# ScalarE instead of VectorE copies transposed shifts and results out of the maximum buffers

## The edit

ScalarE takes over the copies of the kinds "turn" and "attT" out of the maximum buffers. ScalarE's program now follows the same list as TensorE's, so that each copy stands at its place between the exponentials. The release of a buffer is counted in two semaphores, one for each engine, and TensorE waits for both counts. The model that makes the list books the two kinds on ScalarE, which changes the list itself.

```diff
--- before.py
+++ after.py
@@ -99,8 +99,10 @@
         if norms and norms[0][0] <= pe or (k == len(base) and s == NST):
             _, kind, x = norms.pop(0)
             pe = max(pe, free[b] + lat) + (.9 if kind == "out" else .4)
-            dve = max(dve, pe + lat) + {"norm": .5, "attT": .6, "out": 2.5}[kind]
-            free[b] = dve
+            if kind == "attT":
+                act = free[b] = max(act, pe + lat + .1) + .6
+            else:
+                dve = free[b] = max(dve, pe + lat) + {"norm": .5, "out": 2.5}[kind]
             out.append(("rot", len(rot)))
             rot.append((kind, x))
             if kind == "norm":
@@ -109,7 +111,7 @@
                 if normed[Q] == NG:
                     norms.append((dve + 4, "attT", Q))
             elif kind == "attT":
-                norms.append((dve + 4, "out", x))
+                norms.append((act + 4, "out", x))
             continue
         t_step = max(pe, ready[UNIT[s]], exp_done[half] + lat) if s < NST and ready[UNIT[s]] < 1e8 else 1e9
         t_max = 1e9
@@ -129,9 +131,9 @@
                 last_max[UNITS.index(x[:2])] = dve
             else:
                 pe += .22
-                dve = max(dve, pe + lat) + .6
-                ready[x] = dve + 2.4
-            free[b] = dve
+                act = max(act, pe + lat + .1) + .6
+                ready[x] = act + 2.4
+            free[b] = dve if kind == "max" else act
             out.append(("rot", len(rot)))
             rot.append((kind, x))
             k += 1
@@ -160,6 +162,8 @@
 
 ORDER, ROT, _ = schedule()
 NROT = len(ROT)
+ON_ACT = ("turn", "attT")
+FREED = {who: [sum((x[0] in ON_ACT) == who for x in ROT[:k]) for k in range(NROT + 1)] for who in (False, True)}
 ATTT_AT = {x: k for k, (kind, x) in enumerate(ROT) if kind == "attT"}
 NORM_AT = {x: k for k, (kind, x) in enumerate(ROT) if kind == "norm"}
 
@@ -810,7 +814,15 @@
         shift_set = [s_(f"shift_set{u}") for u in range(4)]
         (av_done, av_free, max_final, hi_split, mx_ready, mx_free, shift_split, shift_row) = (s_(n) for n in (
             "av_done", "av_free", "max_final", "hi_split", "mx_ready", "mx_free", "shift_split", "shift_row"))
-        rec_ready = s_("rec_ready")
+        rec_ready, act_free = s_("rec_ready"), s_("act_free")
+        FB, AB = L * FREED[False][NROT], L * FREED[True][NROT]
+
+        def wait_freed(eng, k):
+            if FREED[False][k]:
+                eng.wait_ge(mx_free, FB + FREED[False][k])
+            if FREED[True][k]:
+                eng.wait_ge(act_free, AB + FREED[True][k])
+
         RB, SB, UB = L * NROT, L * NST, L * NU
         GB = L * NG // 2
 
@@ -878,7 +890,8 @@
                 def rotate(k):
                     kind, x = ROT[k]
                     buf = mxb[k % MXBUF]
-                    pe.wait_ge(mx_free, RB + k + 1)
+                    if k >= MXBUF:
+                        wait_freed(pe, k - MXBUF + 1)
                     if kind == "max":
                         gg, Q, j, qb, c = x
                         p, w = gg % 2, max_width(x)
@@ -903,13 +916,13 @@
                             mm = pe.transpose(buf[:].bitcast(BF)[0:2 * GH, qb * P:(qb + 1) * P], nsh[:, x % 4, qb, :], m.identb[:])
                         mm.then_inc(mx_ready, 1)
                     elif kind == "attT":
-                        pe.wait_ge(mx_free, RB + max(NORM_AT[u] for u in range(NU) if UNITS[u][1] == x) + 1 + MXBUF)
+                        wait_freed(pe, max(NORM_AT[u] for u in range(NU) if UNITS[u][1] == x) + 1)
                         for qb in range(TPC):
                             mm = pe.transpose(buf[:, qb * P:(qb + 1) * P], att[:, x * TPC + qb].rearrange("p h d -> p (h d)"),
                                               m.consts[:, C_ID:C_ID + P])
                         mm.then_inc(mx_ready, 1)
                     elif kind == "out":
-                        pe.wait_ge(mx_free, RB + ATTT_AT[x] + 1 + MXBUF)
+                        wait_freed(pe, ATTT_AT[x] + 1)
                         for qb in range(TPC):
                             mm = pe.matmul(buf[:, qb * P:(qb + 1) * P], attT[:, qb * P:(qb + 1) * P], m.wo[L], start=True, stop=True)
                         mm.then_inc(mx_ready, 1)
@@ -969,22 +982,38 @@
                         act.wait_ge(mx_ready, RB + NORM_AT[u - 2] + 1)
                     act.copy(avs[:, u % 2, :], avb[:]).then_inc(av_free, 1)
 
-                for s, (g, Q, kb) in enumerate(STEPS):
-                    off = step_off(s)
-                    act.wait_ge(av_done, SB + s + 1)
-                    for half in range(2):
+                for item in ORDER:
+                    if item[0] == "rot" and ROT[item[1]][0] in ON_ACT:
+                        kind, x = ROT[item[1]]
+                        buf = mxb[item[1] % MXBUF]
+                        act.wait_ge(mx_ready, RB + item[1] + 1)
+                        if kind == "attT":
+                            act.copy(attT[:], buf[:]).then_inc(act_free, 1)
+                            continue
+                        if x >= 4:
+                            act.wait_ge(shift_set[x % 4], 16 * (L * (NU // 4) + x // 4))
+                        act.copy(shrow[:, x % 4, :], buf[:].bitcast(BF)[0:2 * GH, 0:CH]).then_inc(shift_row, 1)
+                        act.wait_ge(shift_row, UB + x + 1)
+                        act.sem_inc(act_free, 1)
+                    elif item[0] == "scores":
+                        _, s, half = item
+                        off = step_off(s)
+                        if half == 0:
+                            act.wait_ge(av_done, SB + s + 1)
                         act.wait_ge(st_ready[half], SB + s + 1)
                         act.activation(probs[:, s % 2, 2 * half:2 * half + 2, off:CH], st[half][:, :, off:CH], ACT.Exp,
                                        scale=SCALE).then_inc(exp_done[half], 1)
-                    if kb == 0 and s:
-                        evacuate(UNIT[s] - 1)
-                evacuate(NU - 1)
+                        if half == 1 and STEPS[s][2] == 0 and s:
+                            evacuate(UNIT[s] - 1)
+                        if half == 1 and s == NST - 1:
+                            evacuate(NU - 1)
+
 
             @block.vector
             def _(v):
-                if L == 0:
-                    v.sem_inc(mx_free, MXBUF)
                 for k, (kind, x) in enumerate(ROT):
+                    if kind in ON_ACT:
+                        continue
                     buf = mxb[k % MXBUF]
                     v.wait_ge(mx_ready, RB + k + 1)
                     if kind == "max":
@@ -998,25 +1027,17 @@
                                                          ALU.add, ALU.max, dst)
                         ins.then_inc(mx_free, 1)
                         if (j, qb, c) == (GH - 1, TPC - 1, Q):
-                            v.wait_ge(mx_free, RB + k + 1 + MXBUF)
+                            v.wait_ge(mx_free, FB + FREED[False][k + 1])
                             v.tensor_reduce(mx[:, u % 4, :], mxp[:, u % 4, :, 0:Q + 1], AX.X, ALU.max, negate=True).then_inc(max_final, 1)
                             v.wait_ge(max_final, UB + u + 1)
                             ns = nsh[:, u % 4].rearrange("p q (j s) -> p (q j) s", s=2)
                             v.tensor_copy(ns[:, :, 0], mx[:, u % 4, :]).then_inc(hi_split, 1)
                             v.wait_ge(hi_split, UB + u + 1)
                             v.tensor_tensor(ns[:, :, 1], mx[:, u % 4, :], ns[:, :, 0], ALU.subtract).then_inc(shift_split, 1)
-                    elif kind == "turn":
-                        if x >= 4:
-                            v.wait_ge(shift_set[x % 4], 16 * (L * (NU // 4) + x // 4))
-                        v.tensor_copy(shrow[:, x % 4, :], buf[:].bitcast(BF)[0:2 * GH, 0:CH]).then_inc(shift_row, 1)
-                        v.wait_ge(shift_row, UB + x + 1)
-                        v.sem_inc(mx_free, 1)
-                    elif kind == "attT":
-                        v.tensor_copy(attT[:], buf[:]).then_inc(mx_free, 1)
                     elif kind == "out":
                         xs = m.x[:, x * TPC:(x + 1) * TPC].rearrange("p b d -> p (b d)")
                         v.tensor_tensor(xs, xs, buf[:], ALU.add).then_inc(mx_free, 1)
-                        v.wait_ge(mx_free, RB + k + 1 + MXBUF)
+                        v.wait_ge(mx_free, FB + FREED[False][k + 1])
                         ln.stats(v, x)
                     else:
                         g, Q = UNITS[x]
```

## What the kernel has to compute

```python
h = layernorm(x) * (1 + ca) + sa
q, k = apply_rope(heads(h @ W_q)), apply_rope(heads(lat(h) @ W_uk))   # layer 0: latent keys and values; layer 1: per-head q, k, v
scores = jnp.einsum('bhqd,bhkd->bhqk', q, k) / jnp.sqrt(8)            # 16 heads of 8, T = 2048
attn = softmax(where(causal, scores, -inf))
x = x + ga * (einsum('bhqk,bhkd->bqhd', attn, v).reshape(b, t, 128) @ W_o)
h = layernorm(x) * (1 + cb) + sb
x = x + gb * ffn(h)          # 8 experts, top 2; layer 1 with a shared expert
```

## The kernel as it stood

| | |
|---|---|
| time, median of 3 runs | 1407.61 us (1405.33 to 1408.94) |
| profiled execution, its own time | 1402.41 us |
| its span | 1400.5 us |
| PE busy | 1158.2 us (83%) |
| VectorE (DVE) busy | 933.0 us (67%) |
| ScalarE (ACT) busy | 695.2 us (50%) |
| 100 to 150 us: PE, DVE, ACT busy; granted clock | 45.91, 43.30, 25.54 of 50 us; 0.92 |
| 250 to 300 us | 48.76, 43.91, 33.85 of 50 us; 1.00 |
| 450 to 500 us | 49.24, 35.59, 35.40 of 50 us; 1.00 |

### One profiled run, no edit

How to read it: one execution, slowest core, us unless ns; L and a number is a source line. 1 busy time by engine, 2 the same in 40 slices (tenths; PEclk the granted TensorE clock), 3 DMA queues, 4 the chain that set the end, 5 groups by cost and what they waited for, 6 DMA issues and landing times. The chain is left out here.

```text
span 1400.5 us, 39448 instructions
## 1 busy us (share of the span) xinstructions
PE 1158.2 (83%) x16562; PEld 582.6 (42%) x16563; DVE 933.0 (67%) x2570; ACT 695.2 (50%) x928; POOL 234.7 (17%) x340
## 2 busy tenths in 40 slices
PE   6788999999999983098468999999899997648993
PEld 4433434443344533066223334434344444326662
DVE  5888989897888823001558998989798853413443
ACT  4334656666666662043434547666567674202331
POOL 2530000102000002635121000201100000352442
PEclk9679999999999995589679999999999997779997
DMA  3540002403020000121353201411300000011113
GB/s 135 158 79 18 18 18 41 83 19 73 18 80 5 5 2 16 49 73 42 102 145 55 67 14 55 63 32 26 52 3 4 6 3 2 25 37 35 47 49 107
DMA packets 43493, 65.16 MB, mean 47 GB/s; under 512 B 6816, under 2 KB 34624, under 8 KB 42128
## 3 DMA queue, kind: packets, MB, share of 16 engines
q1 hardware_dynamic: 35904, 38.75, 9.6%
q0 software_dynamic: 7424, 24.00, 8.3%
HBM read 45.42 MB, written 18.92 MB: 46 GB/s over the span
## 5 line engine op out<-in xcount | busy, mean ns | idle before, releaser
L977 ACT ACTIVATE probs_at<-st 128x1024 f32<-128x1024 f32 (+3 forms) x640 | 545.2, 897 | 323.4 <-PE st L930 220.9
L995 DVE TENSOR_REDUCE mxp_at<-mx 128x1 f32<-128x512 f32 x768 | 497.3, 685 | 68.1 <-PE mx L897 66.8
L897 PE MATMUL mx<-ks,qs 128*32 128x512 bf16 (+3 forms) x5120 | 392.3, 368 | 39.1 <-DVE mxp_at L995 11.6
L930 PE MATMUL st<-qs,ks 128*32 128x512 bf16 (+3 forms) x5120 | 363.6, 355 | 12.5 <-DMA qs<-shrow_at 9.2
L948 PE MATMUL av<-probs_at,vs 128*32 128x512 f32 (+3 forms) x2560 | 290.9, 530 | 0.3
L897 PEld LDWEIGHTS mx<-ks,qs 128*32 128x32 bf16 x5120 | 136.9, 97 | 343.9 <-DVE mxp_at L995 141.2
L997 DVE CUSTOM_DVE_ANT_0 junk_at<-mx,maskN 128x384 f32<-128x384 f32 (+3 forms) x512 | 241.0, 485 | 40.5 <-PE mx L897 37.6
L930 PEld LDWEIGHTS st<-qs,ks 128*32 128x32 bf16 x5120 | 133.8, 98 | 100.0 <-ACT probs_at L977 23.4
L1212 POOL DMA_INDIRECT perm<-rows,pos x64 | 62.2, 972 | 441.0 <-SPq L1321 214.8
L934 PE MATMUL st<-maskTb,identb 128*32 128x128 bf16 x2048 | 103.6, 220 | 0.0
L948 PEld LDWEIGHTS av<-probs_at,vs 128*32 128x32 f32 x2560 | 69.7, 111 | 48.0 <-issue 6.1
(11 more groups left out here) (245 smaller groups left out, 1027.9 us busy)
## 6 DMA issues: line engine op xcount, KB each, us to landing
qs<-q_parts POOLq DMA_DIRECT2D x54, 128.0 KB, 5.8
ks<-k_parts POOLq DMA_DIRECT2D x18, 384.0 KB, 6.7
weights<-in_w_dram SPq DMA_DIRECT2D x16, 256.0 KB, 3.3
perm<-in_pad_dram SPq DMA_DIRECT2D x1, 2600.0 KB, 10.7
rows_f<-perm SPq DMA_DIRECT2D x39, 65.0 KB
rows_f<-perm SPq DMA_DIRECT2D x8, 260.0 KB
got_pj<-eo SPq DMA_DIRECT2D x4, 512.0 KB, 6.2
got_cb<-eo SPq DMA_DIRECT2D x4, 512.0 KB, 5.6
```

The lines of the kernel that those rows point to most:

```text
L897: mm = pe.matmul(buf[z:z + 32, 0:w], QS[p][:, j, (4 * Q + qb) * P + z:(4 * Q + qb) * P + z + 32], KS[p][:, j, c * CH:c * CH + w], start=Tr ...
L930: mm = pe.matmul(st[half][z:z + 32, y, off:CH], KS[p][:, j, kb * P + z:kb * P + z + 32], QS[p][:, j, Q * CH + off:(Q + 1) * CH], start=Tru ...
L977: act.activation(probs[:, s % 2, 2 * half:2 * half + 2, off:CH], st[half][:, :, off:CH], ACT.Exp, scale=SCALE).then_inc(exp_done[half], 1)
L995: ins = v.tensor_reduce(dst, buf[:, 0:w], AX.X, ALU.max)
```

## Forecast, written ahead of the run

The prediction took TensorE and VectorE to bind attention together through the three maximum buffers, VectorE more often the later. From 1407.6 us it took 11 us gained and added 4 us of stalls: about 1400.5 us, range 1386 to 1413 us.

## Measured

Run time went up by 0.53%.

The changed kernel took 1414.01 us, the kernel before 1406.73 us (medians of 13 runs each). The ratio is 1.0053, with a 95% interval of 1.0036 to 1.0069: slower by about half a per cent, or 7 us. The forecast was 1400.5 us, with a range up to 1413 us.

What follows compares the result with a forecast made beforehand.

Steps and rivals of the forecast that it cites:

- term of 11 us gained: Attention, VectorE: 0.6 of the moved copies' time lies where VectorE ends the wait, giving 11 us gained.
- bind together through the three buffers: Attention: TensorE and VectorE limit each other through the three maximum buffers; VectorE is the later partner more often, not always.
- TensorE's larger sum of waits: From 140 to 560 us, TensorE's weight loads for maximum tiles waited 55.5 and 35.0 us for VectorE's reductions.
- largest row, 22.5 us: From 140 to 560 us, VectorE's largest wait for TensorE's maximum-tile matmuls was 22.5 us.
- a share, 0.6, of 18.5 us of copies: VectorE loses 32 shift and 8 result copies, 18.5 us in both layers; 0.6 counted where VectorE ends the wait.
- forecast net gain of 7 us: Whole kernel: 11 us gained on VectorE's copies less 4 us of TensorE stalls, from 1407.6 to about 1400.5 us.
- the 16.4 us: VectorE's standstill before the result copies, whose transposes came late; the change takes it from VectorE, but none counted as gain.
- 4 us of stalls: TensorE stalls 0.1 us for each of the 40 copies moved to ScalarE, 4 us in all.
- 24 us as the strongest way to end slower: Copies regularly behind an exponential in progress on ScalarE; TensorE waits some 0.6 us for each of 40, about 1421 us.
- 33.85 of 50 us: ScalarE's busy time at 250 to 300 us, taken as showing room, with slack for about 24 us of copies.
- no new table load: ScalarE: copies beside exponentials need no new table load, since copies of the values already stand between exponentials.
- some microseconds either way: TensorE's list: the new order of maximum tiles and scores can move the time by some microseconds; not in the sum.

## Afterwards

### Why the prediction was wrong

**The main cause.** The change carries a second change along: the model that orders TensorE's work was altered with it, and the new order is slower. The prediction's sum had no term for it, and its term of 11 us gained did not come. With the new order alone, the copies still on VectorE, the kernel took 1415.07 us against 1405.54 us before (ratio 1.0075, 1.0045 to 1.0105). With the copies alone on ScalarE and the old order it took 1404.31 us (ratio 0.9997, 0.9975 to 1.0019). The loss sits in the later part of the order, behind step 90 of the 160 score steps of a layer: with the new order only there, and the copies on ScalarE, the ratio was 1.0046 (1.0022 to 1.0070); with the new order only ahead of step 90 it was 0.9999 (0.9979 to 1.0019). In the slow part, the new order puts four more maximum tiles ahead of the same scores, and TensorE waits longer for reductions in front of three shift transposes (1.2 instead of 0.1 us); which of the two weighs more stays open. The stretch grows from about 39.7 to 41.8 us in each layer, and the following stretch, with fewer such tiles, gives nothing back.

**What bounds the kernel: half right.** The prediction said that TensorE and VectorE bind together through the three buffers, which the traces bear out. It took TensorE's larger sum of waits as a sign that VectorE ends most of them in a way that less work would shorten, and set against it only VectorE's largest row, 22.5 us, without the 14.2 us of its masked reductions. With the copies moved and the old order VectorE had about 8 us less work between 140 and 560 us. TensorE's waits for it fell from 90.5 to 88.4 us only, and VectorE's own waits for maximum tiles rose from 36.7 to 45.7 us.

**The gain of 11 us: wrong.** It came from a share, 0.6, of 18.5 us of copies. With the move alone, what the copies cost on ScalarE included, the ratio was 0.9997 (0.9975 to 1.0019). The forecast net gain of 7 us (11 less 4) would have been 0.995, which lies outside that interval. The reason shows in the timeline. At 10 of the 32 shift copies VectorE got no further at all: at one of them a copy of 0.41 us and a wait of 0.20 us stood between two reductions before, a wait of 0.52 us afterwards, and the next reduction began 0.61 us after the same predecessor began in both. At the other 22 VectorE began its next instruction 0.50 to 0.85 us earlier, but at 19 of these nothing of it was left eight instructions later, because VectorE then waited for tiles that TensorE made no sooner. So nearly all of the copies' time was time that VectorE could not use otherwise.

**The waits in front of the result copies: rightly not counted.** The prediction left the 16.4 us out of the sum. They were not removed: VectorE's wait in front of its next instruction, the addition of the output product, grew from 25.9 to 42.7 us with the copies moved and the old order, 16.8 us more.

**The cost on ScalarE: smaller than feared.** The prediction counted 4 us of stalls and named 24 us as the strongest way to end slower. Its reading that ScalarE is busy 33.85 of 50 us at most was a little low (35.40 us from 450 to 500 us), without effect. The copies took 575 and 586 ns on ScalarE in the changed kernel. All waits put down to them came to 2.5 us, of which 1.0 us were ScalarE's own. ScalarE did stand 80.0 us in front of the shift copies, waiting for the transposes, but its waits for TensorE in front of the exponentials fell from 362.3 to 275.5 us. There was no new table load, as predicted: the exponential's line has two in both kernels. A copy that is late behind an exponential was not what made the kernel slower: with the copies on ScalarE and the old order it was as fast as before.

**The new order: named, but not priced.** This is the step that failed most. The prediction gave it one sentence, that the order can move some microseconds either way, and left it out of the sum. It decided the result, +7 us for the change as a whole, as the gain that stood against it came to nothing. The double waits of TensorE on two semaphores, which the prediction did not consider, cost nothing that can be seen: with one wait for each buffer the ratio was 1.0059 (1.0033 to 1.0085), the same loss.

### What to carry to other kernels

When a change moves work between engines and also feeds an ordering that is made ahead of time, treat the order as a change of its own and build each alone; here the move was worth nothing that could be measured, and the order cost 0.5% with it and 0.75% by itself. Before counting the busy time of a moved instruction as a gain, look in the timeline at the instructions behind it: if the engine waits for its supplier there or a few instructions later, and the supplier does not wait for the moved instruction, the instruction was free. Tiles drawn ahead of other work, as here, are a loss if the stretch that they come from does not become shorter.

### What the runs showed that was not expected

Moving 40 copies to an engine that works in order between exponentials disturbed those hardly at all. With the copies moved and the old order, the exponentials from the 192nd to the 288th of the 320 of a layer kept their distance to those of the kernel before within about 0.2 us at both ends (3.87 and 3.74 us in layer 0, 1.69 and 1.85 us in layer 1), though five shift copies and a result copy lie in between. The shift copy (8x512, bf16) takes about as long on ScalarE, 575 ns, as the result copy (128x512, fp32), 586 ns; on VectorE the same two copies take 404 and 692 ns. So the one became slower and the other faster by the move. The Trainium skill, PSUM — Partial Sum Buffer, section Engine vs sequencer instructions, says that ScalarE's and VectorE's queues are strictly first in, first out. The trace agrees: with the result copies gone, VectorE did not go past the missing output product but waited 16.8 us more for it.
